# Second-phase q and k projected as channels by tokens, with the rotary embedding applied in that layout

## The diff under test

The second phase's q and k are projected with channels on the partitions and tokens in the free dimension: four parts of k and four of q, each of 128 channels by 512 tokens. Parts 0 and 1 are the plain channels of 8 heads each, parts 2 and 3 the first and the second rotary halves of all 16 heads (the host reorders the columns of the two rotary weights so). VectorE multiplies each rotary part by cosine and sine tables of the same shape, subtracts and adds the terms, ScalarE writes the high part and VectorE the difference. The parts are stored straight into `split_s`, which now has two copies. The copies, rotation and sums by tokens and the second phase's transposes of q and k go away. GpSimd's additions for the residual sum (`out`, second phase) stand five steps later in its own list, and the table of steps is set anew.

```diff
+PARTS = (("k", 0), ("k", 1), ("k", 2), ("k", 3), ("q", 0), ("q", 1), ("q", 2), ("q", 3))
+ROT_LO = 3
+PART_STEPS, ROT_STEPS, V_STEPS = (5, 7, 8, 11, 14, 15, 19, 20), (18, 27), (30, 35, 38, 40)
...
         put((1, 4), [("kv_d", j), ("q_d", j)])
-        for n in range(2 * NT):
-            put((6 + 2 * n, 7 + 2 * n), [("qk", j, n), ("rope", j, n)])
-        put((23, 27, 35, 39), each("v", j, NT))
-        for g, m in enumerate(((30, 32), (37, 40), (45, 48), (55, 56))):
-            put(m, turns(j, g))
+        put(PART_STEPS, each("part", j, len(PARTS)))
+        put(ROT_STEPS, [("rot", j, c) for c in "kq"])
+        put([m + ROT_LO for m in ROT_STEPS], [("rot_lo", j, c) for c in "kq"])
+        put(V_STEPS, each("v", j, NT))
...
+    if engine == "POOL":
+        return LAG_ACC if key[0] == "out" else 0
...
-LAG_VALUE, LAG_LO, LAG_W2 = 1, 1, -2
+LAG_VALUE, LAG_ROT, LAG_LO, LAG_W2, LAG_ACC = 1, 1, 1, -2, 5
...
-    split_s = dram("split_s", (NG, P, 4, S))
+    split_s = dram("split_s", (2, NG, P, 4, S))
...
 # SyncE: stores and loads
+            def store_part(j, n):
+                c, a = PARTS[n]
...
+                if a < 2:
+                    ring.wait_read(sp, ("part", j, n))
                 else:
+                    sp.wait_ge(rot_lo, 4 * (j - B) + rotary_no(c, a - 2) + 1)
...
+                    if k < B:
+                        sp.wait_ge(stored, 16 * split_no(k, q // 2))
+                    else:
+                        sp.wait_ge(part_st[n], 16 * 2 * (k - B + 1))
+                        sp.wait_ge(rot_st, 16 * 4 * (k - B + 1))
...
 # TensorE
-                    elif c == 0:
...
-                        product(key, [latent(1, t)], [w2(W2_Q, 512)])
                     else:
-                        ring.wait_free(pe, key)
-                        three(psum[:, ring.bank(key), 0:256], [latent(0, t)], [w2(W2_KU, 256)])
-                        ring.filled(three(psum[:, ring.bank(key), 256:512], tokens(t), w2d(256, 256)), key)
+                elif kind == "part":
+                    if at_[0] == 0:
+                        for x in ("kv_d", "q_d"):
+                            ring.wait_read(pe, (x, j))
+                    c, a = PARTS[at_[0]]
+                    if a < 2:
+                        product(key, [w2((W2_KU if c == "k" else W2_Q) + a * P, P)], [latent("kq".index(c), slice(0, S))])
+                    elif c == "k":
+                        product(key, [rotary(W2_D + n * 512 + 256, a - 2) for n in range(NC)], chans())
+                    else:
+                        product(key, [rotary(W2_Q + 256, a - 2)], [latent(1, slice(0, S))])
...
 # VectorE
-                    V.tensor_tensor(t1, x, wide(rope[:, 0, t, :], RD), ALU.mult)
...
+                elif kind == "part":
+                    c, a = PARTS[at_[0]]
+                    if a < 2:
+                        lo_of(key, split[:, 2 * a, :], split[:, 2 * a + 1, :])
                     else:
+                        ring.wait_full(dve, key)
...
+                        bank = psum[:, ring.bank(key), :]
+                        for x in range(2):
+                            V.tensor_tensor(terms[rotary_no(c, (a - 2) ^ x)][:, x, :], bank, rope[:, x, :], ALU.mult).then_inc(rot, 1)
+                        dve.wait_ge(rot, 2 * n + 2)
+                        dve.sem_inc(ring.free[RING_NO[key] % 2], 1)
+                elif kind == "rot":
...
+                    for a, op in enumerate((ALU.subtract, ALU.add)):
+                        t_ = terms[rotary_no(c, a)]
+                        V.tensor_tensor(t_[:, 1, :], t_[:, 0, :], t_[:, 1, :], op).then_inc(rot_add, 1)
+                elif kind == "rot_lo":
...
+                        V.tensor_tensor(rotated[n][:, 1, :], terms[n][:, 1, :], rotated[n][:, 0, :].bitcast(F32),
+                                        ALU.subtract).then_inc(rot_lo, 1)
```

More of the change, by code:

```diff
@@ L96, in beside_heads @@
                     last = b == NB - 1 and by_turns(b, p + 2)
-                    wait = 28 if b == NB - 2 and c == NC - 1 else 24
+                    wait = 28 if b == NB - 2 and c == NC - 1 else 24 if b < B else 26
                     keys += [(14, ("inverse", b, c)), (17, ("inverse_out", b, c)), (19, ("inverse_in", b, c)),
                              (22 if last else wait, ("divide", b, c)),
-                             (23 if last else wait + 1 if c else 31, ("o_split", b, c))]
+                             (23 if last else wait + 1 if c else 32, ("o_split", b, c))]
                 for m, key in keys:
@@ L104, in beside_heads @@
     if i >= 0:
-        put((23, 27, 31, 35) if phase(j) == 1 else ((25, 29, 33, 37) if k == NB - 1 else (22, 24, 28, 31)), each("out", i, NT))
+        put((23, 27, 31, 35) if phase(j) == 1 else ((24, 27, 31, 35) if k == NB - 1 else (22, 24, 28, 31)), each("out", i, NT))
         if phase(i) == 2:
[L107 to L111, removed]
+            put(((27, 32, 36, 37) if k == NB - 1 else (24, 27, 30, 33)), each("square2", i, NT))
+            put(((41, 42, 42, 42) if k == NB - 1 else (35, 36, 37, 38)), each("norm2", i, 4))
+            put(((45, 46, 49, 49) if k == NB - 1 else (40, 42, 43, 44)), each("scale2", i, NT))
+            put(((51, 52, 54, 55) if k == NB - 1 else (47, 48, 49, 51)), each("x2", i, NC))
+            put(((59, 62) if k == NB - 1 else (55, 58)), each("router", i, 2))
     if k == 0:
@@ L139, in beside_heads @@
         else:
-            put((14, 16, 20, 22), square)
+            put((13, 15, 19, 21), square)
             put((26, 27, 28, 30), norm)
-            put((31, 35, 36, 39), scale)
+            put((31, 35, 36, 40), scale)
         put((60, 61, 62, 63), each("x", after, NC))
@@ L160, with rotary_no, is_plain @@
 LAST = NB - 1
+def rotary_no(c, half):
+    return 2 * "kq".index(c) + half
+def is_plain(key):
+    return key[0] == "part" and PARTS[key[2]][1] < 2
 def is_value(key):
@@ L170, in later @@
     if engine == "ACT":
-        return LAG_VALUE if is_value(key) else 0
+        return LAG_ROT if key[0] == "rot" else LAG_VALUE if is_value(key) else 0
+    if engine == "POOL":
+        return LAG_ACC if key[0] == "out" else 0
     if key[0] == "w2":
         return LAG_W2
-    return LAG_LO if key[0] in ("x", "turn", "kv_d", "q_d", "x2") and not is_value(key) else 0
+    return LAG_LO if is_plain(key) or key[0] in ("x", "turn", "kv_d", "q_d", "x2") and not is_value(key) else 0
 def steps_of(engine):
@@ L240, in numbered @@
     return {key: n for n, key in enumerate(x for x in IN_ORDER if kinds(x))}
-RING_NO = numbered(lambda x: x[0] in ("max", "x", "qk", "v", "turn", "kv_d", "q_d", "back", "turn_o", "out", "x2", "router", "upto"))
+RING_NO = numbered(lambda x: x[0] in ("max", "x", "qk", "part", "v", "turn", "kv_d", "q_d", "back", "turn_o", "out", "x2", "router", "upto"))
 VALUE_NO = numbered(is_value)
-HI_NO = numbered(lambda x: x[0] in ("kv_d", "q_d", "turn_o", "x2") or x[0] in ("x", "turn") and x not in VALUE_NO)
+HI_NO = numbered(lambda x: is_plain(x) or x[0] in ("kv_d", "q_d", "turn_o", "x2") or x[0] in ("x", "turn") and x not in VALUE_NO)
 DIVIDED = [(k, c) for k in range(NB) for c in range(NC) if not by_turns(k, 2 * c)]
@@ L368, in build @@
         assert heads_.where == TILES_AT + TILES_SIZE
+        turned = Strip(TILES_AT)
+        rope = turned("rope", [P, 2, S])
+        terms_at = [turned.where + n * 8 * S for n in range(3)]
+        assert terms_at[-1] + 8 * S <= TILES_AT + 4 * NT * 2 * D
         tiles = Strip(TILES_AT)
@@ L386, in build @@
         kqh, kql = second("kq_hi", [P, 2, S], F32R), second("kq_lo", [P, 2, S], F32R)
-        rp = second("rope_in", [P, 2, H * RD])
+        second.where += 4 * S
         o2h, o2l = second("wo_hi", [P, NC, D], F32R), second("wo_lo", [P, NC, D], F32R)
@@ L398, in build @@
         vals = [rest(f"vals{n}", [P, NT, H, VW]) for n in range(2)]
+        terms_at.append(rest.where)
         vs = rest("vs", [P, 2, S])
+        terms = [at(f"rope_terms{n}", terms_at[n], [P, 2, S]) for n in range(4)]
+        rotated = [at(f"rotated{n}", terms_at[n], [P, 2, S], F32R) for n in range(4)]
         stack = rest("stack", [P, 2, NSTK, S], F32R)
@@ L409, in build @@
         ssh = rest("ssh", [P, NT, 2 * H])
-        rope = rest("rope", [P, 2, NT, RD])
         rwt = yt[:, 0, 0:NC * NE].rearrange("p (c e) -> p c e", e=NE)
         vrow = junk[:, 0:P]
-        wemb = at("w_emb", rest.where - 4 * (2 * NT * RD + NT * 2 * H + S + 2 * NC * S), [P, NC, 2 * D])
+        wemb = at("w_emb", rest.where - 4 * (NT * 2 * H + S + 2 * NC * S), [P, NC, 2 * D])
         last_ = Strip(WEIGHTS_AT)
@@ L467, in build @@
         v_ok, v_hi, v_lo = sem("value_ready"), sem("value_hi"), sem("value_lo")
-        qk_ok = sem("qk_copied")
         hsq, hsum = sem("head_squares"), sem("head_square_sums")
         h_sc = sem("heads_scaled")
-        rot_in, rot, rot_add = sem("rotary_inputs"), sem("rotary_terms"), sem("rotary_added")
+        rope_ld, rot, rot_add = sem("rope_tables_loaded"), sem("rotary_terms"), sem("rotary_added")
```

(127 more changed lines are left out.)

18 lines of the change are left out of this document (3 added, 15 removed).

## The computation

```python
kv_d = x @ kv_d_w                      # 512 -> 128
q_d = x @ q_d_w
k_p = (kv_d @ k_u_w).reshape(b, s, 16, 16)
q_p = (q_d @ q_u_w).reshape(b, s, 16, 16)
v = (kv_d @ v_u_w).reshape(b, s, 16, 32)
k_r = apply_rope((x @ rope_k_w).reshape(b, s, 16, 16), cos, sin)
q_r = apply_rope((q_d @ rope_q_w).reshape(b, s, 16, 16), cos, sin)
k = concatenate([k_p, k_r], -1); q = concatenate([q_p, q_r], -1)
scores = where(causal, q @ k.T / sqrt(32), min)
out = softmax(scores) @ v @ o_w
# apply_rope: x*c + concatenate([-x2, x1])*s, x1 and x2 the two halves of 8 channels
```

## Baseline

| | before |
|---|---|
| median of 3 runs | 1241.45 us (1240.98 to 1243.24) |
| the profiled execution, and its span | 1244.84 us, 1242.3 us |
| busy: TensorE / VectorE / ScalarE / GpSimd | 1139.7 / 730.2 / 571.4 / 333.4 us |
| window 550 to 600 us: TensorE / VectorE / ScalarE busy, granted clock | 49.58 / 27.94 / 25.21 of 50 us, 1.00 |
| window 600 to 650 us: TensorE / VectorE / ScalarE busy, granted clock | 44.65 / 29.36 / 26.90 of 50 us, 0.97 |
| TensorE's waits, 400 to 740 us, longest ones | VectorE's maxima 3.9, ScalarE's exponentials 3.7, loads of maximum rows 3.5 us |

### Profiler output for the unedited kernel

How to read it: one execution, slowest core, us unless ns; L and a number is a source line. 1 busy time by engine, 2 the same in 40 slices (tenths; PEclk the granted TensorE clock), 3 DMA queues, 4 the chain that set the end, 5 groups by cost and what they waited for, 6 DMA issues and landing times.

```text
span 1242.3 us, 18110 instructions
## 1 busy us (share of the span) xinstructions
PE 1139.7 (92%) x5687; PEld 792.8 (64%) x5687; DVE 730.2 (59%) x1716; ACT 571.4 (46%) x1248; POOL 333.4 (27%) x275
## 2 busy tenths in 40 slices
PE   5979989999999899999989989988989999999990
PEld 5745545665566456557757757754657778888870
DVE  6465486468545765656656676574555764444443
ACT  3324365445444555565555555454454752222220
POOL 0413233201320132002022202200234564555530
PEclk9969999999999999999999999999999999999995
DMA  7153344326422842463585574476566745656569
GB/s 282 35 170 119 99 136 134 94 85 202 141 61 59 252 138 73 135 198 106 156 258 126 153 240 129 131 222 176 154 215 238 246 146 102 112 111 112 110 128 371
DMA packets 105609, 191.08 MB, mean 154 GB/s; under 512 B 24141, under 2 KB 34797, under 8 KB 103981
## 3 DMA queue, kind: packets, MB, share of 16 engines
q1 hardware_dynamic: 96700, 169.61, 44.2%
q0 software_dynamic: 8512, 19.93, 8.9%
q10 hardware_dynamic: 304, 0.40, 0.1%
HBM read 118.98 MB, written 65.53 MB: 149 GB/s over the span
## 4 chain that ended last, share of the span: by engine, by line
PE 72%; DVE 8%; DMA 8%; SPq 4%; issue 3%; ACT 3%; POOL 1%; DVEq 0%; ACTq 0%; POOLq 0%
PE psum L992 12%; PE psum L809 9%; PE psum L810 8%; PE psum L811 8%; PE psum L955 6%; PE psum L976 6%; PE psum L1070 3%; PE psum L1072 3%; PE psum L1071 3%; PE psum L818 3%; SPq L568 2%; PE psum L1097 2%; PE psum L1039 2%; PE psum L1099 2%; PE psum L1098 2%
## 5 line engine op out<-in xcount | busy, mean ns | idle before, releaser
L1314 ACT ACTIVATE probs<-psum 128x512 f32<-128x512 f32 (+3 forms) x512 | 256.8, 516 | 215.5 <-PE psum L976 107.0
L1739 DVE TENSOR_REDUCE nmax<-psum 128x1 f32<-128x512 f32 x256 | 171.2, 686 | 125.0 <-PE psum L955 120.2
L955 PE MATMUL psum<-stack 96*128 96x512 f32 (+3 forms) x512 | 209.7, 415 | 10.9 <-DVE nmax L1742 7.9
L992 PE MATMUL psum<-probs,vals 128*33 128x512 f32 (+3 forms) x1024 | 212.5, 537 | 0.0
L976 PE MATMUL psum<-stack 97*128 97x512 f32 (+3 forms) x512 | 198.2, 388 | 11.8 <-ACT probs L1314 7.1
L1742 DVE CUSTOM_DVE_ANT_0 psum<-psum,causal 128x128 f32<-128x128 f32 (+3 forms) x256 | 123.8, 503 | 75.0 <-PE psum L955 73.8
L955 PEld LDWEIGHTS psum<-stack 96*128 96x128 f32 x512 | 99.7, 195 | 83.6 <-issue 58.4
L976 PEld LDWEIGHTS psum<-stack 97*128 97x128 f32 x512 | 98.9, 193 | 38.9 <-ACT probs L1314 17.4
L1450 POOL TENSOR_TENSOR o_lo<-o_chunk,o_hi 128x512 fp32r<-128x512 f32 x31 | 41.9, 1352 | 275.3 <-ACT o_hi L1156 275.3
L992 PEld LDWEIGHTS psum<-probs,vals 128*33 128x33 f32 x1024 | 49.9, 112 | 101.3 <-issue 76.1
L809 PE MATMUL psum<-w_hi,xh 128*128 128x512 f32 (+1 forms) x256 | 95.7, 374 | 6.2 <-POOL xl L1418 4.2
(11 more groups left out here) (247 smaller groups left out, 2279.1 us busy)
## 6 DMA issues: line engine op xcount, KB each, us to landing
stack<-split_s SPq DMA_DIRECT2D x378, 128.0 KB, 3.4
split_s<-split SPq DMA_DIRECT2D x64, 512.0 KB, 3.7
inverse_sums<-inverse_s SPq DMA_DIRECT2D x31, 256.0 KB
xt<-in_x_dram SPq DMA_DIRECT2D x4, 1024.0 KB, 5.5
x_s<-yt SPq DMA_DIRECT2D x4, 1024.0 KB, 5.6
xt<-x_s SPq DMA_DIRECT2D x4, 1024.0 KB, 5.5
res<-x_s SPq DMA_DIRECT2D x4, 1024.0 KB, 10.0
yt<-in_x_dram SPq DMA_DIRECT2D x4, 1024.0 KB, 6.9
```

Of the source, the lines that this page charges most:

```text
L955: sq.filled(nc.tensor.matmul(psum[:, sq.bank(M), 0:n], st[:, 0, t * P:(t + 1) * P], st[:, 1, 0:n], start=True, stop=True), M)
L992: nc.tensor.matmul(psum[at_:at_ + VW, o.bank(p), lo:S], vals[k % 2][:, t, head_of(q, side), :], probs[:, M % NX, lo:S], start=(t == 0), st ...
L1314: sk.cleared(nc.scalar.activation(probs[:, M % NX, lo:S], psum[:, sk.bank(M), lo:S], ACT.Exp, scale=SCALE), M)
L1739: sq.cleared(V.tensor_reduce(out, psum[:, sq.bank(M), :], AX.X, ALU.max, negate=True), M)
```

## Forecast, written ahead of the run

The prediction took TensorE to bound the kernel: 15 us for dropped transposes plus 0.5 for wider matmuls minus 2 for waits and lumps, about 13.5 us won, giving 1228 us, range 1219 to 1239.

## On the chip

New time over old: 0.9842, so faster.

The changed kernel takes 1225.14 us (median of 4 runs, 1222.49 to 1229.93), beside 1241.74 us for the kernel before on the same chip. The ratio is 0.9842, 95% interval 0.9819 to 0.9865: 16.6 us less. The profiled execution is the longest of the four (1229.93 us, span 1227.6 us, mean clock 0.963); the shortest had a mean clock of 0.972.

The account below looks back on a forecast made before the run.

Parts of the forecast that it names:

- the 15 us set down: Second phase's turns of q and k: 128 transposes dropped, 0.117 us of TensorE issue each, 15.0 us won in all.
- the new table, set down as a cost: Projections: first part may wait for its split (some 0.5 us a batch), wide matmuls come in lumps; 2 us taken off.
- TensorE bounds the kernel where the change acts: Batch 5's projections: TensorE busy 49.58 of 50 us, so work taken from it shortens the run; waits about 22 us.
- The projections cost TensorE about the same in either form: Projections over four batches: equal columns before and after, the wider matmuls winning under 1 us.
- VectorE's load stayed even: VectorE: dropped and added work in q and k nearly even, near 13.6 us a batch.
- 6 us a batch: ScalarE: loses about 6 us of work a batch.
- off the path: Work on engines other than TensorE does not shorten the run as long as it stays hidden.
- The slower case that I named: Late VectorE row maxima: TensorE waits some 4 us a batch for score banks; ends near 1245 us; slower 0.07.
- late loads: DMA queue: late stores hold up the row maxima; with the score-bank waits this eats all 15 us.
- The lumps of 12 wide matmuls: Projections: two products of 12 wide matmuls come as lumps of 2.8 us.

## Afterwards

### Why the prediction came out right, and which of its steps did not hold

I forecast 1228 us, and 1225.14 us was measured (ratio 0.9842, 0.9819 to 0.9865). The time came out near by luck: the transposes were worth less than the 15 us set down, and the new table, set down as a cost, gained about as much as was missing.

**Main cause.** The gain has two halves. The new table of steps carries the first: with the table's new places for everything but q, k and v, and with GpSimd's later additions, but q and k projected and turned as before, the kernel took 1233.73 us, a ratio to the kernel before of 0.9911 (0.9894 to 0.9927); the later additions alone gave 1.0001. The second, from 0.9911 to 0.9842, comes with the new layout, and it is about as large as TensorE's time for the transposes there. With 128 transposes of the identity put back into the changed kernel, their result overwritten, it took 1237.14 us (0.9931) with them ahead of the projections and 1235.43 us (0.9905) with them at the steps where q and k used to be turned: both, within their intervals, back at the 0.9911 of the table alone. With the first of these TensorE's busy time over the last five batches of attention was 444.5 us beside 434.5 us. That the transposes alone make the second half is not shown: left out of the old layout they gave little or nothing (below), and no run put the old hand-offs over ScalarE, VectorE and GpSimd back.

**The step that failed: "TensorE bounds the kernel where the change acts."** I took it from a window in which TensorE was busy 49.58 of 50 us, and from waits of about 22 us between 400 and 740 us, of which the trace lists 19.0 us. That window is one half of one batch; over the last five batches of attention (447 to 924 us), beside which the second phase's q and k are projected, TensorE was idle for 30.1 of 477 us, 11.3 us of it waiting for VectorE's row maxima and scalings. The table was set down as costing up to 2 us and never as a gain; it gave 0.9%, 8 to 11 us, and took no matmul away. With the table and the additions alone those 11.3 us fell to 2.5 us, while TensorE's waits for loads from DRAM grew from 3.4 to 13.3 us and its busy time fell by 4.6 us. Which of the moved pieces does it was not tried one by one.

The Trainium skill, in Perfetto Trace Analysis, Identifying the Most-Contended Engine, says that the busy share of matmuls is not a good measure of how close a kernel is to roofline, as pipelined instructions look smaller in the trace. No run here measures that distance; what misled here was the choice of the window, 99% busy beside 93.7% over the five batches.

**The term that was too large: 15 us for 128 transposes.** The issue time was read rightly (0.6 us for a group of four, 0.11 to 0.12 us each), but in the changed kernel they are worth 0.6 to 0.9%, about 8 to 11 us. And it does not hold for the kernel before: with 96 of the 128 left out there, it took 1242.45 us beside 1244.42 us, ratio 0.9975, instead of 10.4 us less; with the new table as well it took 1236.11 us, ratio 0.9910, no less than the table alone. In this last kernel TensorE's busy time over the five batches was only 1.3 us less than with the table alone, not 10.4: the granted clock was lower (0.962 to 0.964 in the mean of a run beside 0.969 to 0.973, of which 0.003 is the difference between two chips), and idle time rose by 3.3 us. So in the old layout time taken from TensorE came back in good part as a lower clock and as idle time. Why the changed kernel, which has still less work for TensorE, keeps a mean clock of 0.963 to 0.972 is open.

**What was right.** The projections cost TensorE about the same in either form: at the traces' spacings (0.12 us for 256 columns, 0.23 us for 512) an estimate gives 40 us before and 39 us after. VectorE's load stayed even (730.2 and 730.3 us). GpSimd lost 24.7 us, and ScalarE 15.9 us, not the 24 that 6 us a batch make; no run put that work back, so that it was off the path is not shown. The slower case that I named, TensorE waiting 4 us a batch for score banks, did not come: its waits for maxima fell from 7.9 to 1.3 us over the five batches. The other part of that case, late loads, did come: the waits for maximum rows and for q and k from DRAM grew from 3.4 to 12.8 us. But they are as long with the new table and the later additions alone (13.3 us), so the new layout's stores are not needed for them. The lumps of 12 wide matmuls are there: counted by the exponentials, step 12 of batches 3 to 6 (counted from 0) starts 2.7 to 3.4 us later than before, counted from the batch's first step; by step 48 three of the four batches are 1.5 to 4.8 us early, and the other is still 0.8 us late.

### What to carry to other kernels

A busy share near 100% in one window does not say that every microsecond taken from that engine is won: add its idle time over the whole stretch, and price the new places of pieces in a table as a change of its own, by running them without the rest. Test a term of the sum from both sides: leaving 96 transposes out of the old layout gave 0 to 3 us here, and putting 128 back into the new one cost 8 to 12 us. Where the work left out is TensorE's, read its granted clock beside its busy time.

### What the hardware showed that I had not expected

In the old layout, less work on TensorE came with a lower clock. With 96 transposes left out, the mean granted clock of a run went from a median of 0.970 to 0.964 in the old table and from 0.971 to 0.962 in the new one (there on two chips, on which the kernel before has 0.970 and 0.967), and most or all that the shorter work should have won was gone (ratios 0.9975, and 0.9910 beside 0.9911). It is no rule: in the changed kernel 128 transposes more did not raise the clock (0.962 to 0.968 and 0.965 to 0.973 in the two kernels with transposes put back, 0.963 to 0.972 without). Within the changed kernel the slowest run has the lowest clock and the fastest the highest: 1229.93 us at 0.963, 1222.49 us at 0.972.

What TensorE did before such a fall is seen in the changed kernel: a score block that had waited 3.90 us for loaded q and k, and the granted clock (the column before the last two) ahead of that wait and from its course on.

```profile
839.03 0.48 PE L1008 MATMUL psum<-stack 96*128 96x128 f32 x1 [3.90 <-DMA stack<-split_s]
```

```profile
828.00:834.00 6.00, 5.22 (x32) 2.77 (x31) 2.38 (x9) 3.28 (x8) 0.01 (x1) 1.00 0.71 234
836.00:848.00 12.00, 8.97 (x33) 5.89 (x35) 3.63 (x15) 3.56 (x8) 0.00 (x0) 0.50 0.51 110
```

From 836 to 848 us the clock is at 0.50, the lower of its two levels (1.2 GHz), for 9 us beyond the end of the wait.

The Trainium skill, in TensorE: Matmul & The Clock Gate, Part 1: The HAM clock gate, says that the throttled state is the default and that activity releases it. The trace agrees in direction here, and with the new table in the old layout: fewer transposes, more idle time (25.7 to 29.0 us over the last five batches of attention) and a lower clock. The transposes put back into the changed kernel, with no higher clock, do not show it.
